# The down product of a mixture of experts in three rounded products, with packed values and shared scratch

### What does this kernel compute?

```python
x = hidden                                   # (8, 512, 128), float32
h = layernorm(x) * (1 + ca) + sa
x = x + ga * attention(h)                    # 16 heads of 8, relative positions, plus a linear part
h = layernorm(x) * (1 + cb) + sb
# 32 experts of width 64, 8 chosen per token; a shared expert of width 128
g = silu(einsum('th,eih->tei', h, w_gate))
u = einsum('th,eih->tei', h, w_up)
routed = einsum('tei,ehi->th', g * u * combine[:, :, None], w_down)
shared = silu(h @ sh_gate.T) * (h @ sh_up.T) @ sh_down.T
x = x + gb * (routed + shared)
```

### What does the change do?

The weights of the down product are split once, at the start, into a rounded part `wd_hi` and a remainder `wd_lo`. In each block GpSimd weighs in place, ScalarE rounds the result to `inner_hi` (two places), GpSimd subtracts for `inner_lo` (one place), and TensorE sums three products. The value tile `v_ones` has its heads 9 columns apart instead of 32; a head's weights still are 32 columns, which now reach into the next heads. Several scratch tiles share places: `k_t` with `x1`, `rest` with `linear_new`, `spread` with the space of `probs`, and `h_t` with `x_keep` for the first batch and with `rel_op` for the others, so that building `rel_op` waits for the value projection.

```diff
-NINNER = 3
+NINNER = 2
+VP = 9
...
-        wd = sb("wd", [P, BLK + 1, P])
+        wd_hi, wd_lo = (sb(n, [P, BLK + 1, P], F32R) for n in ("wd_hi", "wd_lo"))
...
-        v_ones = sb("v_ones", [P, KB, H, 32])
+        v_ones = sb("v_ones", [P, KB, VP * (H - 1) + 32])
...
+        inner_hi, inner_lo = sb("inner_hi", [P, NINNER, S], F32R), sb("inner_lo", [P, S], F32R)
...
             def rel_operands(b):
+                if b > 0:
+                    pool.wait_ge(v_mm, b + 1)
+                    pool.nop(nofuse=True)
                 pool.wait_ge(lead_in, 16 * (b + 1))
...
             def weigh_block(f, n):
                 pool.wait_ge(spread_copied, BLK * f + n + 1)
                 pool.nop(nofuse=True)
-                if n >= NINNER:
-                    pool.wait_ge(down_mm, (BLK + 1) * f + n - NINNER + 1)
+                pool.wait_ge(gated_done, (BLK + 1) * f + n + 1)
+                pool.tensor_tensor(gated[:, n % NGATED, :], gated[:, n % NGATED, :], spread[:, n % NSPREAD, :],
+                                   ALU.mult).then_inc(weighed, 1)
+
+            def inner_rest(f, n):
+                if n >= 1:
+                    pool.wait_ge(down_mm, (BLK + 1) * f + n)
                     pool.nop(nofuse=True)
-                pool.wait_ge(gated_done, (BLK + 1) * f + n + 1)
-                pool.tensor_tensor(inner[:, n % NINNER, :], gated[:, n % NGATED, :], spread[:, n % NSPREAD, :],
-                                   ALU.mult).then_inc(inner_done, 1)
+                pool.wait_ge(inner_rounded, (BLK + 1) * f + n + 1)
+                pool.tensor_tensor(inner_lo[:], gated[:, n % NGATED, :], inner_hi[:, n % NINNER, :],
+                                   ALU.subtract).then_inc(inner_done, 1)
...
                     if feed and k < BLK:
                         weigh_block(b - 1, k)
+                    if feed and 1 <= k <= BLK + 1:
+                        inner_rest(b - 1, k - 1)
...
             def copy_spread(f, n):
                 if n >= NSPREAD:
-                    act.wait_ge(inner_done, ONE + BLK * f + n - NSPREAD + 1)
+                    act.wait_ge(weighed, ONE + BLK * f + n - NSPREAD + 1)
...
+            def round_inner(f, n):
+                if n >= NINNER:
+                    act.wait_ge(down_mm, (BLK + 1) * f + n - NINNER + 1)
+                if n < BLK:
+                    act.wait_ge(weighed, ONE + BLK * f + n + 1)
+                else:
+                    act.wait_ge(gated_done, (BLK + 1) * (f + 1))
+                act.copy(inner_hi[:, n % NINNER, :], gated[:, n % NGATED, :]).then_inc(inner_rounded, 1)
...
                         copy_spread(b - 1, n)
+                    if feed and 1 <= n <= BLK + 1:
+                        round_inner(b - 1, n - 1)
...
-                                         v_ones[:, kb, 4 * c + j, :], probs[:, u % 2, 4 * c + j, :],
+                                         v_ones[:, kb, VP * (4 * c + j):VP * (4 * c + j) + 32], probs[:, u % 2, 4 * c + j, :],
...
             def down_block(f, n):
-                if n < BLK:
-                    pe.wait_ge(inner_done, ONE + BLK * f + n + 1)
-                    src = inner[:, n % NINNER, :]
-                else:
-                    pe.wait_ge(gated_done, (BLK + 1) * (f + 1))
-                    src = gated[:, n % NGATED, :]
-                pe.matmul(bank[7], wd[:, n, :], src, start=(n == 0), stop=(n == BLK)).then_inc(down_mm, 1)
+                pe.wait_ge(inner_done, ONE + (BLK + 1) * f + n + 1)
+                hi, lo = inner_hi[:, n % NINNER, :], inner_lo[:]
+                pe.matmul(bank[7], wd_lo[:, n, :], hi, start=(n == 0), stop=False)
+                pe.matmul(bank[7], wd_hi[:, n, :], lo, start=False, stop=False)
+                pe.matmul(bank[7], wd_hi[:, n, :], hi, start=False, stop=(n == BLK)).then_inc(down_mm, 1)
```

More of the change, by code:

```diff
@@ L112, in build @@
             sb(n, [P, BLK + 1, P], F32R) for n in ("wg_hi", "wg_lo", "wu_hi", "wu_lo"))
-        wd = sb("wd", [P, BLK + 1, P])
-        spread = sb("spread", [P, NSPREAD, S])
+        wd_hi, wd_lo = (sb(n, [P, BLK + 1, P], F32R) for n in ("wd_hi", "wd_lo"))
         sel32 = sb("sel32", [3 * E, E])
@@ L124, in build @@
         rstd = sb("rstd", [P, KB])
-        h_t = sb("h_t", [P, S])
-        q_t, k_t = sb("q_t", [P, S]), sb("k_t", [P, S])
-        rest = sb("rest", [P, S])
+        q_t = sb("q_t", [P, S])
+        x1 = sb("x1", [P, KB, D])
+        k_t = x1[:].rearrange("p n d -> p (n d)")
         q_pc, k_pc, far_pc = (sb(n, [P, 3, S], BF16) for n in ("q_pc", "k_pc", "far_pc"))
@@ L132, in build @@
         linear_new = sb("linear_new", [P, KB, D])
+        rest = linear_new[:].rearrange("p n d -> p (n d)")
         linear_den = sb("linear_den", [P, KB, H])
@@ L140, in build @@
         max_rows = sb("max_rows", [2 * NL, P], BF16)
-        v_ones = sb("v_ones", [P, KB, H, 32])
+        v_ones = sb("v_ones", [P, KB, VP * (H - 1) + 32])
+        v_heads = v_ones[:, :, 0:VP * H].rearrange("p n (h m) -> p n h m", m=VP)
         kst = sb("kst", [P, HP, S], BF16)
@@ L158, in build @@
         silu_g = spare[:, 9 * S:11 * S].rearrange("p (a q) -> p a q", a=2)
-        inner = spare[:, 11 * S:14 * S].rearrange("p (a q) -> p a q", a=NINNER)
+        spread = spare[:, 11 * S:13 * S].rearrange("p (a q) -> p a q", a=NSPREAD)
+        inner_hi, inner_lo = sb("inner_hi", [P, NINNER, S], F32R), sb("inner_lo", [P, S], F32R)
         y_t = spare[:, 14 * S:15 * S]
@@ L165, in build @@
         den_inv = sb("den_inv", [P, KB * H])
-        x1, x_keep = sb("x1", [P, KB, D]), sb("x_keep", [P, KB, D])
+        x_keep = sb("x_keep", [P, KB, D])
+        h_t = [x_keep[:].rearrange("p n d -> p (n d)"),
+               rel_op[:].rearrange("p j a i -> p (j a i)")[:, 0:2 * S].bitcast(F32)]
         mod_y = sb("mod_y", [P, 1])
@@ L196, in build @@
             "p (n i) -> p n i", i=P) for n in range(2))
+        wd32 = spare[:, 0:(BLK + 1) * P].rearrange("p (n i) -> p n i", i=P)
         ps = ctx.enter_context(nc.psum_tensor("ps", [P, 8, 512], F32))
@@ L242, in build @@
         spread_mm, spread_copied = sem("spread_mm"), sem("spread_copied")
+        weighed, inner_rounded = sem("weighed"), sem("inner_rounded")
         gate_mm, up_mm, silu_done, gated_done, inner_done, down_mm = (
@@ L252, in build @@
                    stored, linear_halves, linear_mm, handed_over, lead_copied, lead_stored,
-                   max_stored, inner_done]
+                   max_stored, inner_done, weighed]
         mod_loads = [(c_t, a["c"]), (wmod, a["wmod"]), (bo[:], a["bo"])]
@@ L276, in build @@
         ]
-        expert_loads = [(wg32, a["wg"]), (wu32, a["wu"]), (wd[:], a["wd"])]
+        expert_loads = [(wg32, a["wg"]), (wu32, a["wu"]), (wd32, a["wd"])]
         N_STORES = 5
@@ L488, in _ @@
             pool.tensor_tensor(wu_lo[:], wu32, wu_hi[:], ALU.subtract).then_inc(consts_ready, 1)
+            pool.wait_ge(experts_hi, 3)
+            pool.tensor_tensor(wd_lo[:], wd32, wd_hi[:], ALU.subtract).then_inc(consts_ready, 1)
             def one_batch(b, feed):
@@ L507, in _ @@
                     weigh_block(B - 2, k)
-            for n in range(BLK):
-                weigh_block(B - 1, n)
+                if 1 <= k <= BLK + 1:
+                    inner_rest(B - 2, k - 1)
+            for k in range(BLK + 2):
+                if k < BLK:
+                    weigh_block(B - 1, k)
+                if k >= 1:
+                    inner_rest(B - 1, k - 1)
         @block.scalar
@@ L520, in turned_h @@
                 act.wait_ge(h_turned, ONE + b + 1)
-                act.activation(h_t[:], bank[3], ACT.Identity, bias=mod_pre[:, 0:1],
+                act.activation(h_t[min(b, 1)], bank[3], ACT.Identity, bias=mod_pre[:, 0:1],
                                scale=mod_pre[:, 1:2]).then_inc(h_t_done, 1)
@@ L531, in bias_k @@
                 act.wait_ge(k_mm, b + 1)
-                act.activation(k_t[:], bank[3], ACT.Identity, bias=bk[:]).then_inc(k_biased, 1)
+                act.activation(k_t, bank[3], ACT.Identity, bias=bk[:]).then_inc(k_biased, 1)
             def copy_lead(b):
@@ L622, in feed_last @@
                         copy_spread(f, n)
+                    if n >= 1:
+                        round_inner(f, n - 1)
+                round_inner(f, BLK)
                 scale_output(f)
@@ L632, in _ @@
             act.copy(wu_hi[:], wu32).then_inc(experts_hi, 1)
+            act.copy(wd_hi[:], wd32).then_inc(experts_hi, 1)
             attend(0, True)
@@ L646, in _ @@
             dve.wait_ge(vec_set, 1)
-            dve.memset(v_ones[:, :, :, HD:HD + 1], 1.0).then_inc(vec_set, 1)
+            dve.memset(v_heads[:, :, :, HD:HD + 1], 1.0).then_inc(vec_set, 1)
             dve.memset(group_sum[:, :, G:G + 4], BIG).then_inc(vec_set, 1)
@@ L733, in split @@
                 def split(src, pc, done):
-                    link(dve.tensor_copy(pc[:, 0, :], src[:]))
-                    link(dve.tensor_tensor(rest[:], src[:], pc[:, 0, :], ALU.subtract))
```

(16 more changed lines are left out.)

### What did one profiled run look like?

The page is one execution under the profiler, slowest core; times in us unless marked ns, Lnnn a source line. Parts: engine busy times, 40 slices in busy tenths (PEclk is TensorE's granted clock), DMA queues, the critical chain, the costliest instruction groups (busy, mean ns, idle before and its releaser), DMA issues. The chain is left out here.

```text
span 1308.4 us, 34067 instructions
## 1 busy us (share of the span) xinstructions
PE 1132.5 (87%) x14724; PEld 658.4 (50%) x14724; DVE 720.6 (55%) x1319; ACT 559.1 (43%) x916; POOL 337.5 (26%) x233
## 2 busy tenths in 40 slices
PE   3386965698998989998999989898999989998998
PEld 1125731375446744575446743575346743575554
DVE  7891557444872378543872478553772468502522
ACT  2104620365327642465326642465326642465443
POOL 3600500050222322141221422151231422101333
PEclk9999985699999998999999999999899999999999
DMA  8610221022101131022200221021200221000000
GB/s 156 196 68 24 71 70 60 11 71 52 66 14 30 62 91 39 19 71 43 71 18 20 71 86 44 19 71 41 74 17 20 71 81 49 11 4 10 1 9 9
DMA packets 52022, 65.71 MB, mean 50 GB/s; under 512 B 17393, under 2 KB 46961, under 8 KB 47345
## 3 DMA queue, kind: packets, MB, share of 16 engines
q1 hardware_dynamic: 51872, 63.52, 17.0%
HBM read 44.50 MB, written 19.01 MB: 49 GB/s over the span
## 5 line engine op out<-in xcount | busy, mean ns | idle before, releaser
L552 ACT ACTIVATE probs<-ps 128x512 f32<-128x512 f32 x512 | 292.9, 597 | 189.8 <-PE ps L1087 160.5
L795 DVE TENSOR_REDUCE col_max<-ps 128x2 bf16<-128x1024 f32 x256 | 302.3, 1226 | 89.8 <-PE ps L1059 89.4
L471 POOL TENSOR_TENSOR probs<-probs,spread 128x512 f32<-128x512 f32 x128 | 163.8, 1280 | 540.8 <-DVE probs L810 476.5
L1087 PE MATMUL ps<-qrel,rel 128*128 128x32 bf16 x5120 | 210.2, 194 | 0.0
L568 ACT ACTIVATE probs<-ps 128x512 f32<-128x512 f32 x136 | 81.4, 598 | 271.8 <-PE ps L1137 271.0
L1087 PEld LDWEIGHTS ps<-qrel,rel 128*128 128x128 bf16 x5120 | 180.7, 102 | 0.0
L1103 PE MATMUL ps<-probs,v_ones 128*32 128x256 f32 x2048 | 158.6, 390 | 2.7 <-ACT probs L552 1.7
L1080 PE MATMUL ps<-qst,kst 128*128 128x64 bf16 x2560 | 132.9, 196 | 27.0 <-DMA qst<-max_rows_by_slot 24.7
L1170 PE MATMUL ps<-probs,wd 128*128 128x512 f32 x272 | 151.8, 646 | 0.0
L1048 PE MATMUL ps<-k_pc,content_op 64*128 64x512 bf16 x512 | 97.5, 429 | 55.1 <-DVE col_max L795 45.8
L1080 PEld LDWEIGHTS ps<-qst,kst 128*128 128x128 bf16 x2560 | 100.9, 100 | 87.6 <-issue 50.4
(11 more groups left out here) (162 smaller groups left out, 1288.2 us busy)
## 6 DMA issues: line engine op xcount, KB each, us to landing
qst<-q_pieces SPq DMA_DIRECT2D x96, 64.0 KB
qrel<-q_pieces SPq DMA_DIRECT2D x32, 192.0 KB
qrel<-q_pieces SPq DMA_DIRECT2D x32, 128.0 KB
q_pieces<-q_pc SPq DMA_DIRECT2D x8, 384.0 KB, 3.0
k_pieces<-k_pc SPq DMA_DIRECT2D x8, 384.0 KB, 2.8
q_pieces<-q_even SPq DMA_DIRECT2D x8, 384.0 KB, 3.1
q_pieces<-q_odd SPq DMA_DIRECT2D x8, 384.0 KB, 4.4
k_pieces<-far_pc SPq DMA_DIRECT2D x8, 384.0 KB, 5.0
```

The source lines that it names most:

```text
L471: pool.tensor_tensor(inner[:, n % NINNER, :], gated[:, n % NGATED, :], spread[:, n % NSPREAD, :], ALU.mult).then_inc(inner_done, 1)
L552: act.activation(probs[:, u % 2, :, q0:q0 + QG], bank[n % NT].rearrange("p (h q) -> p h q", q=QG), ACT.Exp, scale=SCORE_SCALE).then_inc(ex ...
L795: dve.tensor_reduce(col_max[:, :, u], ps[:, pair:pair + 2, :], AX_X, ALU.max).then_inc(group_maxima, 1)
L1087: last = pe.matmul(by_query[:, :, j:j + 2], rel[:, t0:t0 + P], qrel[:, :, q0:q0 + 2], start=False, stop=(j == QG - 2), skip_group_check=True)
```

### How long did it take before?

| what | value |
|---|---|
| median of 3 runs | 1309.62 us (1308.61 to 1312.99) |
| profiled execution, its own time | 1310.16 us |
| its span in the trace | 1308.4 us |
| granted TensorE clock, mean | 0.959 of full speed |
| TensorE busy | 1132.5 us, 87% |
| VectorE busy | 720.6 us, 55% |
| ScalarE busy | 559.1 us, 43% |
| GpSimd busy | 337.5 us, 26% |
| down products, line 1170 | 272 instructions, two per block, 151.8 us |

### What was predicted before the run?

TensorE was taken as the limit in the last feed, GpSimd's in-order work after the change; losses 5 + 3 + 4 + 3 + 9 = 24 us, taken as 14, gave 1324 us, range 1297 to 1350, slower 0.72.

### Faster or slower?

Change in run time: +4.2%.

The changed kernel takes 1366.04 us (median of 4 runs, 1365.34 to 1368.95) against 1309.9 us: a ratio of 1.0424, 95% interval 1.041 to 1.0438, some 56 us slower. The direction was forecast, the size was not.

A forecast was written before the change was run, and what follows sets the result against it.

The forecast's parts named there:

- the chain: Weighing, rounding, remainder and down product in turn: down product n+2 starts some 6.2 us after n, 3.1 us per block.
- the gain: Down product on TensorE: three rounded products remove about 0.28 us per block, 38 us over 136 blocks if always TensorE-limited.
- Three rounded products are shorter than one in full precision: Down product on TensorE: three rounded products take 0.69 us where the full-precision one takes 0.97 us.
- The last feed would go at 3.1 us per block: Feed of the last batch: 3.1 us per block instead of 2.79, losing 15 x 0.3 = 5 us.
- the last two blocks in turn: End of the last feed: the single remainder tile makes two blocks go one after the other, about 3 us more.
- The feed beside the last batch's tail would lose 4 us: Feed beside the last batch's tail: partly limited elsewhere, it loses about 4 us.
- The six feeds beside the column maxima would lose 3 us: Six feeds beside column maxima: weighing starts late, after VectorE, waits eat the saving, 3 us net loss in all.
- 9 us more through later maxima: Serial last blocks delay turning the maxima by about 1.5 us per batch, and TensorE waits for those maxima: 9 us.
- A single place for the remainder would make the last blocks go in turn: Ends of feeds: one remainder tile serialises the last two blocks, about 3 us in the last feed, 1.5 us per batch elsewhere.

### Why the prediction had the sign right and the size wrong

The main cause of the 56 us is GpSimd's new subtraction, 1.28 us per block, and it costs in two ways of about the same size. First, it holds up VectorE: with the subtraction made but read by no product the kernel takes 1334.1 us, and without the subtraction 1298.3 us, so 36 us are lost through an operation that is on no product's chain. Second, it stands in the chain to the down product: letting no product wait for it takes the kernel from 1366.0 to 1334.1 us, 32 us. Against both stand 13 us by which the changed kernel without its subtraction is faster than the kernel before (1298.3 against 1311.6 us beside it): 36 + 32 - 13 = 55. The runs took the two costs away in this order only, and the middle time is known to about 5 us.

The forecast saw the chain and the gain. As measured these make 32 - 13 = 19 us, and its own terms made 24 us, of which it took 14. It put the hold, 36 us, at nothing. So the sign was right for a reason that was there, and the size was wrong by the missing term; that the rest of the sum came out near is partly luck, since its terms did not fall where it put them.

**Three rounded products are shorter than one in full precision: right in sign, too large.** The prediction took 0.28 us per block, 38 us in all if TensorE were always the limit. In the last feed, where TensorE is the limit, a block without the remainder took 2.63 us instead of 2.79: 0.16 us. The forecast counted 0.69 us for three products that start 0.23 us apart; they held TensorE 0.80 us, since the first of them took a longer step. Beside the column maxima an undisturbed block went from 4.08 us before to 3.93 us in the changed kernel. With the remainder left out the whole kernel gained 13 us, and the feed beside the last batch's tail gained nothing (60.3 to 60.2 us).

**The last feed would go at 3.1 us per block: right.** It went at 3.05 us, because GpSimd weighs the next block before it makes the remainder. The end was mis-sized: 3 us were forecast for the last two blocks in turn, while from the last up product to the output it took 10.0 us (1350.06 to 1360.09) against 4.6 us, 5.5 us more, the last products at half clock. The last feed lost 11.4 us for 8 forecast.

**The feed beside the last batch's tail would lose 4 us: it lost 12.9 us.** It was taken to be limited elsewhere and so to lose little. With the remainder unread 6.6 us of it came back, and with the subtraction gone another 6.4 us: the chain and the hold each cost half.

**The six feeds beside the column maxima would lose 3 us, and 9 us more through later maxima: the step that failed.** They lost 29.2 us. The chain cost 10.1 us there and what the change saves was worth 10.0 us (883.1 us before, 873.1 us without the subtraction), so waits did eat the saving, as forecast. The other 29.1 us are the hold. The prediction priced GpSimd's second operation by its own duration and by who waits for its result. It left out who cannot work while it runs. Of the steps by which VectorE ranks, chooses and weighs the experts, `pair_lo`, 0.21 us on 64 elements per partition, took 1.05 us in the mean, `masked` 1.03 instead of 0.23 us and `weight` 1.02 instead of 0.29 us. The path that the forecast had in mind, TensorE waiting longer for the maxima of the rows, did not show: those waits fell from 24.7 to 10.3 us.

The hold could be read beforehand: in the kernel before, `pair_hi` already took 1.20 us in the six batches where a weighing ran at the same time, and 0.23 us in the two where none did. The Trainium skill, page "SBUF — State Buffer", section "Who interferes with whom", says that a VectorE instruction with two SBUF inputs contends with a GpSimd instruction that reads SBUF, that one in a mode that uses two ports contends with GpSimd too, and that the ports they share are an exclusive lock, so that the one that comes second is blocked for the whole of the first. The traces agree: `pair_lo` began 0.05 us after a subtraction and ended 0.09 us after its end, and the column maxima and the gating, which read PSUM, kept their means (1226 ns and 685 ns) under the same GpSimd load. `masked` reads one SBUF tile and was held too; in which mode it ran no run shows.

**How lost VectorE time reaches TensorE.** VectorE's routing steps stand before the column maxima of the next batch's scores in its order, and TensorE needs those maxima. With the subtraction made but unread, VectorE was busy 21.8 us longer in the six feeds than without it. TensorE there lost 14.5 us idle, 12.9 us of it in waits for the column maxima, and 14.6 us by doing the same products at a lower mean clock, 0.96 instead of 0.98 of full speed. At one such step of the changed kernel TensorE waited 2.53 us, and then its granted clock was 0.50 over the next four microseconds, the lower of its two levels (1.2 of 2.4 GHz), and 0.74 over the four after; in the kernel before it waited 1.14 us, and the clock was 0.62 and 0.95. From the mean granted clocks, time at the lower level is 2 x (1 - 0.959) x 1308 = 107 us in the kernel before, 2 x (1 - 0.936) x 1364 = 175 us in the changed one, 158 us with the remainder unread and 114 us without it. The clock is not always part of it: with one more subtraction per block in the kernel before, time at the lower level was 114 us, near the 107 us without, and there the loss in the six feeds, 13.8 us, was mostly waiting for the column maxima (29.1 against 18.3 us).

**The rival reading, that GpSimd is simply busier in every block, fell.** With the remainder unread and only 3 of 17 subtractions per feed cut to 8 columns, those behind which VectorE ranks, chooses and weighs, the kernel took 1304.8 us instead of 1334.1 us. By the share of blocks it would have been 6 us. And one more subtraction per block in the kernel before, on constants and read by nothing, cost 18.5 us there (1330.1 against 1311.6 us), without any of the change's other parts.

**A single place for the remainder would make the last blocks go in turn: right.** With two places for it instead of one the changed kernel took 1353.2 us, 13 us less. The forecast had taken some 12 us for it, 3 us at the last feed's end and 1.5 us for each of six feeds; two places gave back 4.5 us in the last feed and 5.5 us in the six, so the total agrees better than its parts. What is left of the chain is put down to the order on GpSimd, which no run changed.

### What carries over to other kernels?

An operation moved to an idle engine is priced in two ways: who waits for its result, and who is held while it runs. Look in the trace for short operations whose duration matches what is left of a neighbour's on another engine, and ask what stands behind them in order. Only the few pieces that meet such steps may matter: here shortening 3 of 17 gave back 29 of 36 us. That run leaves part of the remainder unmade, so it shows where the cost lies and is no remedy; moving the three pieces to another moment was not tried.

### What did the runs show of the hardware?

- A two-operand VectorE operation of 64 elements per partition that met a GpSimd subtraction of 1.28 us ended with it, at 1.32 us instead of 0.21 us; so did `masked`, one tile of 128 elements per partition and a constant, at 1.35 us instead of 0.23 us. The column maxima and the gating, which read PSUM, kept their durations (1226 and 685 ns in the mean).
- TensorE's full-precision 128x512 product was issued as two instructions 0.43 us apart; products of rounded parts started 0.23 us apart, and three of them held the engine 0.80 us with the step before the first. In the last feed, three rounded products in place of one in full precision made a block 0.16 us shorter (2.63 against 2.79 us).
- A wait of 2.53 us was followed by some six microseconds at the lower clock level, a wait of 1.14 us at the same place in the kernel before by some three and a half, so that a delay of about 1 us on VectorE came back larger on TensorE.
